# Pre-LN layer on 8 cores: the last two tiles projected ahead of the remaining FFN, transposed by TensorE, the last one finished in column halves

## The chip, the cores and the metric

The kernel runs on the 8 cores of one Trainium2 chip. Each core takes one of the 8 batch entries (4096 tokens of 1024 numbers) and the whole of the weights; the cores exchange nothing and never wait for one another. The metric is the device time of the slowest core, in microseconds (us).

## The reference

One layer with 16 heads, for each of the 8 batch entries:

```
x = x + attn(layernorm(x))
x = x + ffn(layernorm(x))

attn:  q, k, v = y @ W_qkv.T, split in heads of 64
       q = exp(-q*q/2);  k = exp(-k*k/2)
       kv = sum over tokens of k_i v_i;  ksum = sum of k_i
       out = (q @ kv) / (q . ksum + 1e-6);  out @ W_proj.T + b_proj
ffn:   both y and the weight quantised in blocks of 32 columns:
       scale = max|block| / 7.5, value / scale rounded to a grid of 6-bit numbers, times scale
       yd @ wd.T + bias
```

## The kernel before

The tokens of a core form NT = 32 tiles of 128. The first phase (up to about 283 us) computes k and v of all tiles and sums their product; the sum is then merged into the projection weights, so that one projection per tile is left. The second phase, which the change touches at its end, makes q in 64 chunks (q_chunk(i), a strip of 256 tokens by a quarter of the columns) and takes the tiles through these steps:

- TensorE: proj(n, g), L340, two halves g of 512 columns, 8 matmuls each (L353), into the PSUM tensor att.
- VectorE: residual1(n), L557: x + att into x, with the row sums. Releases rs1.
- ScalarE: norm2(n), L628 to L643: six operations from the row sums to the normalised tile in l2. Releases nr2.
- POOL: add_bf(n), L719: adds the FFN bias to x. Releases xf.
- VectorE: quant(...), L490 to L500: block maximum (L492), two small operations on the scales (L494, L496), multiplied and rounded into y8 (L498), multiplied back into xdb as bf16 (L500). The scales lie in the PSUM tensor tr. Releases xq.
- SP: a transposing DMA (L260) from xdb to one of three buffers in ln_tm.
- TensorE: ffn(n, g), L357, two halves of 8 matmuls (L366), into ffp. For n > 0 it waits until VectorE has added tile n - 1.
- VectorE: residual2(n), L565: x + ffp into x (L569). Releases rs2. SP then stores 512 KB (L264).

Each engine works its instructions in program order. The order is written out by hand, as one loop over n on each engine. TensorE does, in round n, q_chunk(2n+4) and q_chunk(2n+5), the halves of proj(n) with the small denominator matmuls between them, and ffn(n - 2). VectorE does residual1(n), quant of tile n - 1, normalise_q for the two chunks (L549) and residual2(n - 2). ScalarE does the exponentials of the chunks and norm2(n). POOL does add_bf(n - 1) and the projection bias of tile n + 3 (L717). SP transposes tile n - 1, stores tile n - 2 and loads tile n + 5. The q chunks end with round 29 and the loads earlier, so in rounds 30 to 33 only proj, ffn and the steps between them are left:

```
for n in range(NT + 2):
...
            if n < NT:
                proj(n, 0)
...
            if n >= 2:
                ffn(n - 2, 0)
                ffn(n - 2, 1)
```

PSUM has mm0 and mm1 (q chunks), att, ffp, kvp2 (denominators) and tr. In the last rounds mm0, mm1 and kvp2 have no work left.

Of the kernel before, what the change touches and what calls it, by code (L numbers as in the profile page):

```python
# [15 lines left out]
D = 1024  # L16
# [6 lines left out]
def build_nc():  # L23
# [55 lines left out]
    tr = pst("tr", [128, 1024], BF16)  # L79
    mm01 = [pst("mm%d" % i, [128, 512], F32) for i in range(2)]  # L80

    att = pst("att", [128, 1024], F32)
    ffp = pst("ffp", [128, 1024], F32)
    mm = [mm01[0][:], mm01[1][:], att[:, 0:512], att[:, 512:1024]]
    kvp = [ffp[:, 0:512], ffp[:, 512:1024], pst("kvp2", [128, 512], F32)[:]]

    cst = sem("cst")
# [40 lines left out]
    xtr = [sem("xtr%d" % i) for i in range(3)]  # L128
    rs2 = sem("rs2")
    xb = sem("xb")  # L130
    xf = sem("xf")
# [46 lines left out]
    def lnz(i):  # L178
        return vt[:, (i % 2) * 1024:(i % 2 + 1) * 1024].bitcast(F32)

    def zb(i):
# [36 lines left out]
    def sync_program(e):  # L218
# [36 lines left out]
        for n in range(1, NT + 3):  # L255
            if n <= NT:
                if n >= 4:
                    e.wait_ge(fmm, 2 * (n - 3))
                e.wait_ge(xq, n)
                e.dma_start_transpose(out=xdT(n - 1).rearrange("p (c i) -> p c i", c=8),  # L260
                                      in_=xds(n - 1)).then_inc(xtr[(n - 1) % 3], 16)
            if 2 <= n < NT + 2:
                e.wait_ge(rs2, n - 1)
                e.dma_start(out=out_d[128 * (n - 2):128 * (n - 1), :],  # L264
                            in_=xs2(n - 2)).then_inc(sto[(n - 2) % 8], 16)
            if n >= 3 and n + 5 < NT:
                e.wait_ge(sto[(n - 3) % 8], 16 * ((n - 3) // 8 + 1))
                load(n + 5, xs2(n + 5), (n + 5) % 8)
        for s in range(8):
            e.wait_ge(sto[s], 16 * (NT // 8))  # L270

    def tensor_program(e):
# [155 lines left out]

        for n in range(NT + 2):
            i = 2 * n + 4  # L430
            if 0 < n and i < 64:
                q_chunk(i)
                q_chunk(i + 1)
            if n < NT:
                proj(n, 0)
            if i < 64:
                den(i)
            if n < NT:
                proj(n, 1)
            if i < 64:  # L440
                den(i + 1)
            if n >= 2:
                ffn(n - 2, 0)
                ffn(n - 2, 1)

    def vector_program(e):
# [123 lines left out]

        for n in range(NT + 2):
            i = 2 * n + 4
            if n < NT:
                residual1(n)
            if 1 <= n <= NT:
                e.wait_ge(nr2, n)
                if n >= 3:
                    e.wait_ge(xtr[n % 3], 16 * (n // 3))
                quant(l2s(n - 1), xds(n - 1), xq, tr[:, 0:192].bitcast(F32))
            if i < 64:  # L580
                normalise_q(i)
                normalise_q(i + 1)
            if n >= 2:
                residual2(n - 2)

    def scalar_program(e):
# [86 lines left out]
        q_exp(5)  # L673
        for n in range(NT + 2):
            i = 2 * n + 4
            if 0 < n and i < 64:
                q_exp(i)
                q_exp(i + 1)
            if i < 64:
                z_exp(i)  # L680
                z_exp(i + 1)
            if n < NT:
                norm2(n)

    def gpsimd_program(e):
# [41 lines left out]
        for n in range(NT + 1):  # L727
            if n >= 1:
                e.wait_ge(qzc, min(2 * n + 6, 64))
                add_bf(n - 1)  # L730
            if n + 3 < NT:
                add_bp(n + 3)

    with nc.Block() as block:
# [44 lines left out]
```

## Time and profile before

| what | value |
|---|---|
| median of 3 runs | 658.51 us (657.71 to 658.87) |
| the profiled execution, its own time | 654.65 us |
| its span on the slowest core, core 7 | 653.1 us |
| spans of the cores 0 to 7 | 644.0, 649.1, 647.8, 652.4, 647.0, 652.0, 647.2, 653.1 us |
| TensorE busy (matmuls) on core 7 | 602.5 us, 92% |
| VectorE, ScalarE, POOL busy on core 7 | 388.6, 368.6, 159.8 us |

All times in the rows are of core 7 of the profiled execution, counted from the start of its span, unless another core is named. Busy time of TensorE is the matmuls' (PE); the loads of its stationary operand are PEld. SPq is the queue of DMA issues of SyncE. "Idle before" is the time for which the engine had nothing to do ahead of a row, with what ended it.

### The profile page before, as it was taken

The numbers are of one execution on the slowest core, as the hardware profiler recorded it, in microseconds if no ns is written. First come the engines' busy times: TensorE is split into PE (matmuls) and PEld (weight loads), VectorE is DVE, ScalarE is ACT, GpSimd is POOL, SyncE is SP. The second block draws the span as 40 slices with busy tenths as digits, with TensorE's granted clock in tenths as the row PEclk, the third lists the DMA queues.
The fourth block names the chain that finished last, engine by engine and source line by source line (L and its number), as shares of the span: only waits on it lengthen the run. The fifth ranks groups of instructions, "written<-read, shape, count | busy, mean of one in ns | idle before, by whom it ended". The sixth has DMA issues, their size and how long they took to land.

```text
span 653.1 us, 10955 instructions; the slowest of 8 cores (644.0 to 653.1 us)
## 1 busy us (share of the span) xinstructions
PE 602.5 (92%) x3520; PEld 334.0 (51%) x3520; DVE 388.6 (60%) x585; ACT 368.6 (56%) x687; POOL 159.8 (24%) x87
## 2 busy tenths in 40 slices
PE   1479999989999999988899999999999999999875
PEld 0235444434444444465566565656565656565532
DVE  4223346646557756454757575757575757575784
ACT  2241333323433334368878787878787878787740
POOL 3000000000000000023252525252525252535250
PEclk9889999989999999999999999999999999999998
DMA  8991378985777765223032535252525252524133
GB/s 170 212 207 39 56 142 134 202 178 107 200 178 167 155 149 142 65 66 129 18 124 86 162 82 161 82 161 83 162 80 163 81 162 82 162 81 129 51 96 130
DMA packets 87945, 82.26 MB, mean 126 GB/s; under 512 B 72656, under 2 KB 72656, under 8 KB 87504
## 3 DMA queue, kind: packets, MB, share of 16 engines
q1 hardware_dynamic: 85296, 70.53, 39.1%
q0 software_dynamic: 2592, 11.01, 10.0%
q8 instruction: 30, 0.49, 0.3%
q14 instruction: 27, 0.22, 0.1%
HBM read 55.57 MB, written 16.78 MB: 111 GB/s over the span
## 4 chain that ended last, share of the span: by engine, by line
PE 81%; DMA 8%; DVE 4%; issue 2%; ACT 1%; DVEq 1%; ACTq 1%; SPq 0%; POOL 0%; POOLq 0%
PE ffp L366 16%; PE att L353 16%; PE mm L315 16%; PE mm L291 15%; PE att L291 14%; DMA xr<-x 5%; DMA lnT<-ln_tm 2%; PE kvp L327 2%; PE ffp L300 1%; DMA ln_tm<-xdb 1%; DVE y L498 1%; DVE xdb L500 1%; DVEq L493 1%; DVEq L467 1%; DVE tr L492 1%
## 5 line engine op out<-in xcount | busy, mean ns | idle before, releaser
L353 PE MATMUL att<-wk_sb,wv_sb 128*128 128x512 bf16 x512 | 120.9, 379 | 3.4 <-DVE wv_sb L549 3.4
L721 POOL TENSOR_TENSOR xr<-xr,kt 128x1024 f32<-128x1024 f32 x32 | 75.3, 2355 | 198.5 <-DVE wv_sb L549 190.4
L366 PE MATMUL ffp<-wd_sb,ln_tm 128*128 128x512 bf16 x512 | 117.0, 382 | 7.3 <-DMA ln_tm<-xdb 5.8
L291 PE MATMUL mm<-wk_sb,lnT 128*128 128x512 bf16 x480 | 113.8, 391 | 7.8 <-DMA lnT<-ln_tm 4.2
L315 PE MATMUL mm<-lnT,wq_sb 128*128 128x256 bf16 x1024 | 117.2, 273 | 0.0
L315 PEld LDWEIGHTS mm<-lnT,wq_sb 128*128 128x128 bf16 x1024 | 100.1, 98 | 17.6
L291 PE MATMUL att<-wv_sb,lnT 128*128 128x512 bf16 x480 | 108.4, 379 | 0.0
L562 DVE SCALAR_TENSOR_TENSOR xr<-att,xr 128x1024 f32<-128x1024 f32 x32 | 39.2, 1225 | 105.3 <-PE att L353 105.3
L484 DVE CAST vt<-att 128x512 bf16<-128x512 f32 x60 | 41.4, 690 | 90.1 <-PE att L291 90.1
L717 POOL TENSOR_TENSOR xr<-xr,kt 128x1024 f32<-128x1024 f32 x32 | 75.5, 2364 | 76.4 <-DMA kt<-bffn 76.4
L590 ACT ACTIVATE lv<-mv,eps 128x1 f32<-128x1 f32 x32 | 9.4, 294 | 130.4 <-DVE mv L468 130.4
L366 PEld LDWEIGHTS ffp<-wd_sb,ln_tm 128*128 128x128 bf16 x512 | 50.1, 98 | 63.6 <-issue 10.8
L291 PEld LDWEIGHTS mm<-wk_sb,lnT 128*128 128x128 bf16 x480 | 47.7, 100 | 68.4 <-issue 16.6
L353 PEld LDWEIGHTS att<-wk_sb,wv_sb 128*128 128x128 bf16 x512 | 49.9, 98 | 51.6 <-issue 4.9
L291 PEld LDWEIGHTS att<-wv_sb,lnT 128*128 128x128 bf16 x480 | 45.8, 98 | 50.0
L622 ACT ACTIVATE vt<-kvp,eps 128x512 f32<-128x512 f32 x64 | 44.0, 687 | 32.1 <-PE kvp L327 31.9
L606 ACT ACTIVATE sqb<-mm 128x512 f32<-128x512 f32 x60 | 34.9, 582 | 27.9 <-PE mm L291 27.9
L614 ACT ACTIVATE sqb<-mm 128x512 f32<-128x512 f32 x64 | 38.1, 595 | 16.7 <-PE mm L315 16.7
L626 ACT ACTIVATE vt<-vt 128x512 bf16<-128x512 f32 x64 | 40.3, 630 | 9.1 <-issue 0.8
L610 ACT ACTIVATE kt<-sqb 128x512 bf16<-128x512 f32 x64 | 40.3, 630 | 7.0 <-issue 0.4
L618 ACT ACTIVATE wv_sb<-sqb 128x512 bf16<-128x512 f32 x64 | 40.3, 630 | 6.0
L569 DVE TENSOR_TENSOR xr<-ffp,xr 128x1024 f32<-128x1024 f32 x32 | 39.0, 1219 | 6.4 <-PE ffp L366 6.4
(77 smaller groups left out, 553.8 us busy)
## 6 DMA issues: line engine op xcount, KB each, us to landing
xr<-x SPq DMA_DIRECT2D x59, 512.0 KB, 4.3
out<-xr SPq DMA_DIRECT2D x32, 512.0 KB, 2.9
l<-wf SPq DMA_DIRECT2D x8, 512.0 KB, 7.2
xr<-x POOLq DMA_DIRECT2D x5, 512.0 KB, 14.3
wv_sb<-wv POOLq DMA_DIRECT2D x2, 1024.0 KB, 25.9
wq_sb<-wq POOLq DMA_DIRECT2D x4, 512.0 KB, 8.8
xr<-wp POOLq DMA_DIRECT2D x4, 512.0 KB, 7.1
wk_sb<-wk POOLq DMA_DIRECT2D x2, 512.0 KB, 11.4
```

What stands on the lines that cost most here:

```text
L291: m = e.matmul(mm[i % 4], lnT_tile(c, n), w_half(w, c, h), start=(c == 0), stop=(c == 7))
L315: m = e.matmul(mm[i % 2][:, 256 * j:256 * (j + 1)], w_cols(wq, c, 128 * (2 * p + j), 128), lnT[:, c * NTOK + st * 256:c * NTOK + (st + 1) ...
L353: m = e.matmul(mm[2 + g], qs(4 * st + c // 2)[:, o:o + 128], w_half(wk, c, g), start=(c == 0), stop=(c == 7))
L366: m = e.matmul(kvp[g], xdT(n)[:, 128 * c:128 * (c + 1)], w_cols(wd, c, 512 * g), start=(c == 0), stop=(c == 7))
L484: e.tensor_copy(vts(n)[:, 520 * h:520 * (h + 1)].rearrange("p (b k) -> p b k", k=130)[:, :, 0:128], mm[group_no[("v", h, n)] % 4].rearrang ...
L562: e.scalar_tensor_tensor(x, att[:], 1.0, x, ALU.mult, ALU.add, accum_out=rsum[:, q:q + 1]).then_inc(rs1, 1)
L610: e.activation(kts(n)[:, 512 * h:512 * (h + 1)], sqs(k), AF.Exp, scale=-0.5).then_inc(kex, 1)
L618: e.activation(qs(i), sqs(i), AF.Exp, scale=-0.5).then_inc(qex, 1)
L622: e.activation(lnz(i), kvp[2], AF.Ln, bias=eps6[:]).then_inc(zln, 1)
L626: e.activation(zb(i), lnz(i), AF.Exp, scale=-1.0).then_inc(zex, 1)
L717: e.tensor_tensor(xs2(n), xs2(n), bp_bc, ALU.add).then_inc(xb, 1)
L721: e.tensor_tensor(xs2(n), xs2(n), bf_bc, ALU.add).then_inc(xf, 1)
```

## The change

On TensorE rounds 30 and 31 are written out: both halves of proj(30), the first half of ffn(28), proj(31), the second half of ffn(28), then ffn(29) to ffn(31). Tiles 30 and 31 are no longer transposed by a DMA, but by eight TensorE transposes each, into kvp2 (named trl), which ScalarE then copies to the ln_tm buffer (evict_last). For tile 31 these are two groups of four column blocks. Each tile of the tail gets a PSUM tensor of its own: 28 and 31 ffp, 29 mm01 (mm0 and mm1 as one tensor), 30 att. The FFN results of tiles 28 and 29 are copied by ScalarE from PSUM to a part of vt (copy_ffn) and added to x by POOL instead of VectorE. VectorE quantises tile 31 in two column halves (the maximum and scales still for the whole tile) and adds its result in two halves, each of which SP stores by itself.

```
@@ -77,12 +77,18 @@
     wpv = xr[:, 4 * D:8 * D].bitcast(BF16)
 
     tr = pst("tr", [128, 1024], BF16)
-    mm01 = [pst("mm%d" % i, [128, 512], F32) for i in range(2)]
+    mm01 = pst("mm01", [128, 1024], F32)
 
     att = pst("att", [128, 1024], F32)
     ffp = pst("ffp", [128, 1024], F32)
-    mm = [mm01[0][:], mm01[1][:], att[:, 0:512], att[:, 512:1024]]
+    mm = [mm01[:, 0:512], mm01[:, 512:1024], att[:, 0:512], att[:, 512:1024]]
     kvp = [ffp[:, 0:512], ffp[:, 512:1024], pst("kvp2", [128, 512], F32)[:]]
+
+
+    trl = kvp[2].bitcast(BF16)
+
+    def ffo(n):
+        return mm01[:] if n == NT - 3 else att[:] if n == NT - 2 else ffp[:]
 
     cst = sem("cst")
     iot = sem("iot")
...
@@ -177,6 +188,10 @@
 
     def lnz(i):
         return vt[:, (i % 2) * 1024:(i % 2 + 1) * 1024].bitcast(F32)
+
+
+    def ffc(n):
+        return vt[:, (n % 2) * 2048:(n % 2 + 1) * 2048].bitcast(F32)
 
     def zb(i):
         return vt[:, 2048 + (i % 2) * 512:2048 + (i % 2 + 1) * 512]
@@ -253,21 +268,31 @@
 
 
         for n in range(1, NT + 3):
-            if n <= NT:
+            if n <= NT - 2:
                 if n >= 4:
                     e.wait_ge(fmm, 2 * (n - 3))
                 e.wait_ge(xq, n)
                 e.dma_start_transpose(out=xdT(n - 1).rearrange("p (c i) -> p c i", c=8),
                                       in_=xds(n - 1)).then_inc(xtr[(n - 1) % 3], 16)
-            if 2 <= n < NT + 2:
+            if 2 <= n < NT - 2:
                 e.wait_ge(rs2, n - 1)
                 e.dma_start(out=out_d[128 * (n - 2):128 * (n - 1), :],
                             in_=xs2(n - 2)).then_inc(sto[(n - 2) % 8], 16)
             if n >= 3 and n + 5 < NT:
                 e.wait_ge(sto[(n - 3) % 8], 16 * ((n - 3) // 8 + 1))
                 load(n + 5, xs2(n + 5), (n + 5) % 8)
+        for n in range(NT - 4, NT - 2):
+            e.wait_ge(rsp, n - NT + 5)
+            e.dma_start(out=out_d[128 * n:128 * (n + 1), :], in_=xs2(n)).then_inc(sto[n % 8], 16)
+        e.wait_ge(rs2, NT - 3)
+        e.dma_start(out=out_d[128 * (NT - 2):128 * (NT - 1), :],
+                    in_=xs2(NT - 2)).then_inc(sto[6], 16)
+        for h in range(2):
+            e.wait_ge(rs2, NT - 2 + h)
+            e.dma_start(out=out_d[128 * (NT - 1):128 * NT, 512 * h:512 * (h + 1)],
+                        in_=xs2(NT - 1)[:, 512 * h:512 * (h + 1)]).then_inc(sto[7], 16)
         for s in range(8):
-            e.wait_ge(sto[s], 16 * (NT // 8))
+            e.wait_ge(sto[s], 16 * (NT // 8) + (16 if s == 7 else 0))
 
     def tensor_program(e):
         def transposes(src, use):
@@ -426,22 +451,61 @@
 
 
 
-        for n in range(NT + 2):
+        for n in range(NT - 2):
             i = 2 * n + 4
-            if 0 < n and i < 64:
+            if n > 0:
                 q_chunk(i)
                 q_chunk(i + 1)
-            if n < NT:
-                proj(n, 0)
-            if i < 64:
-                den(i)
-            if n < NT:
-                proj(n, 1)
-            if i < 64:
-                den(i + 1)
+            proj(n, 0)
+            den(i)
+            proj(n, 1)
+            den(i + 1)
             if n >= 2:
                 ffn(n - 2, 0)
                 ffn(n - 2, 1)
+
+
+        def ffn_half(n, g, cs):
+            for c in cs:
+                m = e.matmul(ffo(n)[:, 512 * g:512 * (g + 1)], xdT(n)[:, 128 * c:128 * (c + 1)],
+                             w_cols(wd, c, 512 * g), start=(c == 0), stop=(c == 7))
+            if 7 in cs:
+                m.then_inc(fmm, 1)
+
+        def tail_transposes(n, cs):
+            for c in cs:
+                m = e.transpose(trl[:, 128 * c:128 * (c + 1)], xds(n)[:, 128 * c:128 * (c + 1)], ident[:])
+            m.then_inc(ttl, 1)
+
+        p, q = NT - 2, NT - 1
+        proj(p, 0)
+        proj(p, 1)
+        ffn(NT - 4, 0)
+        proj(q, 0)
+        proj(q, 1)
+        ffn(NT - 4, 1)
+        e.wait_ge(xtr[(NT - 3) % 3], 16 * ((NT - 3) // 3 + 1))
+        e.wait_ge(qsq, 64)
+        ffn_half(NT - 3, 0, range(8))
+        ffn_half(NT - 3, 1, range(8))
+        e.wait_ge(xq, p + 1)
+        e.wait_ge(zln, 64)
+        tail_transposes(p, range(8))
+        e.wait_ge(rs1, NT)
+        e.wait_ge(tel, 1)
+        ffn_half(p, 0, range(8))
+        e.wait_ge(xqh, 1)
+        tail_transposes(q, range(4))
+        ffn_half(p, 1, range(8))
+        e.wait_ge(xqh, 2)
+        e.wait_ge(tel, 2)
+        tail_transposes(q, range(4, 8))
+        e.wait_ge(fcp, 1)
+        ffn_half(q, 0, range(4))
+        ffn_half(q, 1, range(4))
+        e.wait_ge(tel, 3)
+        ffn_half(q, 0, range(4, 8))
+        ffn_half(q, 1, range(4, 8))
 
     def vector_program(e):
         e.memset(eps5[:], 1e-5)
@@ -568,11 +632,10 @@
             e.wait_ge(fmm, 2 * n + 2)
             e.tensor_tensor(x, ffp[:], x, ALU.add).then_inc(rs2, 1)
 
-        for n in range(NT + 2):
+        for n in range(NT):
             i = 2 * n + 4
-            if n < NT:
-                residual1(n)
-            if 1 <= n <= NT:
+            residual1(n)
+            if n >= 1:
                 e.wait_ge(nr2, n)
                 if n >= 3:
                     e.wait_ge(xtr[n % 3], 16 * (n // 3))
@@ -580,8 +643,38 @@
             if i < 64:
                 normalise_q(i)
                 normalise_q(i + 1)
-            if n >= 2:
+            if 2 <= n < NT - 2:
                 residual2(n - 2)
+
+
+        n = NT - 1
+        t = tr[:, 0:192].bitcast(F32)
+        am, s6, inv = t[:, 0:32], t[:, 32:64], t[:, 64:96]
+        e.wait_ge(nr2, NT)
+        e.tensor_reduce(am, blk(l2s(n)), AX.X, ALU.max, apply_absolute_value=True)
+        e.drain()
+        e.tensor_scalar(s6, am, 64.0 / 7.5, 64e-30, ALU.mult, ALU.max)
+        e.drain()
+        e.reciprocal(inv, s6)
+        e.drain()
+        e.wait_ge(xtr[(n - 2) % 3], 16 * ((n - 2) // 3 + 1))
+        for h in range(2):
+            o, b = 512 * h, 16 * h
+            e.tensor_tensor(blk(y8[:, o:o + 512]), blk(l2s(n)[:, o:o + 512]),
+                            inv[:, b:b + 16].broadcast_to([128, 16, 32]), ALU.mult, saturate=False)
+            e.drain()
+            e.tensor_tensor(blk(xds(n)[:, o:o + 512]), blk(y8[:, o:o + 512]),
+                            s6[:, b:b + 16].broadcast_to([128, 16, 32]), ALU.mult).then_inc(xqh, 1)
+        x = xs2(n - 1)
+        e.wait_ge(xf, n)
+        e.wait_ge(fmm, 2 * n)
+        e.tensor_tensor(x, ffo(n - 1), x, ALU.add).then_inc(rs2, 1)
+        x = xs2(n)
+        e.wait_ge(xf, NT)
+        for h in range(2):
+            e.wait_ge(fmm, 2 * n + 1 + h)
+            e.tensor_tensor(x[:, 512 * h:512 * (h + 1)], ffo(n)[:, 512 * h:512 * (h + 1)],
+                            x[:, 512 * h:512 * (h + 1)], ALU.add).then_inc(rs2, 1)
 
     def scalar_program(e):
         def rstd1(n):
@@ -671,7 +764,7 @@
                 e.activation(w_half(wk, i // 2, 1), (mm[3] if i % 4 == 1 else kvp[1]), AF.Copy,
                              bias=0.0).then_inc(mca, 1)
         q_exp(5)
-        for n in range(NT + 2):
+        for n in range(NT):
             i = 2 * n + 4
             if 0 < n and i < 64:
                 q_exp(i)
@@ -679,8 +772,22 @@
             if i < 64:
                 z_exp(i)
                 z_exp(i + 1)
-            if n < NT:
-                norm2(n)
+            norm2(n)
+
+        def copy_ffn(n):
+            e.wait_ge(fmm, 2 * n + 2)
+            e.activation(ffc(n), ffo(n), AF.Copy, bias=0.0).then_inc(fcp, 1)
+
+        def evict_last(n, o, width, k):
+            e.wait_ge(ttl, k)
+            e.activation(xdT(n)[:, o:o + width], trl[:, o:o + width], AF.Copy, bias=0.0).then_inc(tel, 1)
+
+        e.wait_ge(qzc, 64)
+        copy_ffn(NT - 4)
+        evict_last(NT - 2, 0, D, 1)
+        copy_ffn(NT - 3)
+        evict_last(NT - 1, 0, 512, 2)
+        evict_last(NT - 1, 512, 512, 3)
 
     def gpsimd_program(e):
         e.iota(ident[:].bitcast(I16), [[-1, 128]], base=0, channel_multiplier=1,
@@ -730,6 +837,10 @@
                 add_bf(n - 1)
             if n + 3 < NT:
                 add_bp(n + 3)
+        e.drain()
+        for n in range(NT - 4, NT - 2):
+            e.wait_ge(fcp, n - NT + 5)
+            e.tensor_tensor(xs2(n), xs2(n), ffc(n), ALU.add).then_inc(rsp, 1)
 
     with nc.Block() as block:
         block.sync(sync_program)
```

## Rows read from the trace of the kernel before

**Rows 1.** The page's chain that ended last: share of the span by engine.

```profile
PE 81%; DMA 8%; DVE 4%; issue 2%; ACT 1%; DVEq 1%; ACTq 1%; SPq 0%; POOL 0%; POOLq 0%
```

**Rows 2.** The chain in order of time, 615 to 653 us: start, duration, what.

```profile
619.14 3.41 DMA ln_tm<-xdb
...
622.80 3.61 PE ffp L366 x16
...
635.74 2.78 DMA ln_tm<-xdb
...
638.77 4.92 PE ffp L366 x16
...
648.88 1.23 DVE xr L569
```

**Rows 3.** Timeline from 626 us: start, duration, instruction, [idle before <- releaser].

```profile
626.25 3.62 PE L353 MATMUL att<-wk_sb,wv_sb 128*128 128x512 bf16 x16
...
628.25 1.22 SPq L260 DMA_TRANSPOSE ln_tm<-xdb  x1
...
629.97 1.23 DVE L562 SCALAR_TENSOR_TENSOR xr<-att,xr 128x1024 f32<-128x1024 f32 x1 [0.67 <-PE att L353]
...
631.25 3.61 PE L366 MATMUL ffp<-wd_sb,ln_tm 128*128 128x512 bf16 x16 [1.39 <-DMA ln_tm<-xdb]
...
633.93 1.24 ACT L643 ACTIVATE l<-xr,nb,rstd 128x1024 f32<-128x1024 f32 x1
634.43 1.22 DVE L500 TENSOR_TENSOR xdb<-y,tr 128x1024 bf16<-128x1024 fp8e4 x1
635.31 2.35 POOL L721 TENSOR_TENSOR xr<-xr,kt 128x1024 f32<-128x1024 f32 x1 [4.95 <-ACT l L643]
635.57 1.22 DVE L569 TENSOR_TENSOR xr<-ffp,xr 128x1024 f32<-128x1024 f32 x1
...
636.71 1.22 DVE L492 TENSOR_REDUCE tr<-l 128x32 f32<-128x1024 f32 x1
...
638.72 1.22 DVE L498 TENSOR_TENSOR y<-l,tr 128x1024 fp8e4<-128x1024 f32 x1
...
645.15 3.61 PE L366 MATMUL ffp<-wd_sb,ln_tm 128*128 128x512 bf16 x16 [1.48 <-DVE xr L569]
```

**Rows 4.** Windows (busy time per engine, TensorE's granted clock, DMA), and two weight loads.

```profile
630.00:635.00 5.00, 3.61 (x16) 1.49 (x16) 4.70 (x7) 3.30 (x7) 0.37 (x1) 1.00 0.38 127
...
638.70:641.00 2.30, 2.23 (x6) 0.87 (x7) 2.21 (x2) 0.00 (x0) 0.00 (x0) 0.50 0.32 126
...
640.00 0.15 PEld L366 LDWEIGHTS ffp<-wd_sb,ln_tm 128*128 128x128 bf16 x1 [0.28 <-issue]
...
640.43 0.15 PEld L366 LDWEIGHTS ffp<-wd_sb,ln_tm 128*128 128x128 bf16 x1 [0.28 <-issue]
```

**Rows 5.** Single operations: transposes (timeline), then by line with ns min/median/max or mean.

```profile
10.57 1.01 PE L277 MATMUL tr<-ident,ln_tm 128*128 128x128 bf16 x8 [10.57 <-DVE ln_tm L477]
...
285.86 0.61 PE L277 MATMUL tr<-ident,xdb 128*128 128x128 bf16 x8
...
L596 ACT ACTIVATE xdb<-tr x1: 1006/1006/1006, 287.3 to 287.3; 128x1024 bf16<-128x1024 bf16 x1
...
L484 DVE CAST vt<-att 128x512 bf16<-128x512 f32 x60 | 41.4, 690 | 90.1 <-PE att L291 90.1
...
L549 DVE TENSOR_TENSOR wv_sb<-wv_sb,vt x64: 417/419/1369, 291.0 to 619.3; 128x512 bf16<-128x512 bf16 x64
```

**Rows 6.** The 32 stores of L264, and the window behind the last add.

```profile
DMA to landing us min/median/max: 2.6/2.9/4.9
...
650.00:653.10 3.10, 0.00 (x0) 0.00 (x0) 0.10 (x1) 0.00 (x0) 0.00 (x0) 0.77 0.42 169
```

**Rows 7.** Timeline of core 0 and of core 5: the FFN of tile 30.

```profile
630.58 3.40 PE L366 MATMUL ffp<-wd_sb,ln_tm 128*128 128x512 bf16 x15 [4.05 <-DMA ln_tm<-xdb]
...
636.42 6.18 PE L366 MATMUL ffp<-wd_sb,ln_tm 128*128 128x512 bf16 x16 [3.89 <-DMA ln_tm<-xdb]
```

More of the change, by code:

```diff
@@ L129, in build_nc @@
     rs2 = sem("rs2")
+    xqh = sem("xqh")
+    ttl = sem("ttl")
+    tel = sem("tel")
+    fcp = sem("fcp")
+    rsp = sem("rsp")
     xb = sem("xb")
```

## The prediction

> **What bounds the kernel now.** I read the page's chain first, then the chain of the last 38 us in order of time, then the timeline there, then the windows with the clock, then single operations. The page says TensorE: 81% of the chain [rows 1]. Core 7, the slowest, ends differently. From 616.8 on TensorE has only 96 matmuls left, some 21 us at their usual pace, and the chain runs through hand-overs of a tile from one engine to the next [rows 2]. The reader is to see two transposing DMAs in it (3.41 and 2.78 us), the FFN of tile 30 stretched to 4.92 us, and, in the timeline, an FFN of tile 31 that waits for nothing but VectorE's add of tile 30, because both tiles use the PSUM tensor ffp (1.48 us, [rows 3]).
>
> The timeline shows what each hand-over waits for [rows 3]. Tile 31's first residual starts at 629.97, when its projection ends. ScalarE's norm of tile 31 then lasts until 635.17, VectorE's quantisation of tile 30 until 635.65. TensorE starts the FFN of tile 29 at 631.25, bound by the landing of the DMA issued at 628.25, ends it at 634.86, and is idle until 638.77. There the clock is 0.50, its lower level of 1.2 GHz: weight loads, one for each matmul, follow at 0.427 us [rows 4], against (626.25 - 622.80)/16 = 0.216 us [rows 2, 3]. So tile 30's FFN pays 4.92 - 3.61 = 1.3 us for the idle time before it. No core waits for another, so the sum for the slowest core is the sum for the metric.
>
> **The change part by part.** I rebuild core 7's tail on its own time axis. Up to 622.80 nothing moves: the wait for normalise_q, ffn(27), proj(30) and the landing that releases ffn(28) are the same.
>
> Projection of tile 31 ahead of the second half of ffn(28): one half is eight matmuls, 8 x 0.216 = 1.73 us, so the projection starts at 624.53 and ends at 628.15 (3.62 us, [rows 3]) instead of 629.87. It needs residual1(30), done a microsecond earlier in the old order too. VectorE is just free then: it ended tile 29's quantisation right before the DMA issue of 628.25, and the add of tile 28 that stood behind it is gone from VectorE. So the residual of tile 31 starts at 628.25, 1.72 us earlier. Norm of tile 31: done 633.45. Quantisation of tile 30: done 633.93.
>
> FFN of tile 29: its input still comes by DMA, its output now goes to mm01, which is free. It starts at 631.25 and feeds TensorE until 634.70. The 0.77 us by which tile 30's quantisation is ready earlier is therefore slack. If that DMA came 1 us later, everything behind it would.
>
> Eight transposes on TensorE in place of the DMA: the same operation from the same tensor took 0.61 us for eight [rows 5], so they end at 635.31. ScalarE's eviction of 1024 bf16 columns took 1.01 us [rows 5]: 635.37 to 636.40. Together 1.75 us from TensorE's last FFN matmul, where a DMA of 2.78 us and its issue stood [rows 2]. The Trainium skill (TensorE: Matmul & The Clock Gate, Part 4: PE-mode transpose) has the full clock not engage for transposes; the row at 285.86, in the middle of full-speed matmuls, contradicts it for their duration, as eight at 10.57, behind idle time, took 1.01 us [rows 5]. By the page, the 16 new transposes, all on the path, would cost 0.8 us more.
>
> From 636.45 TensorE has work without a break: ffn(30) half 0 to 638.18, four transposes (0.23) to 638.41, half 1 to 640.13, four transposes to 640.36, 16 matmuls of tile 31, the last result at 640.36 + 3.61 = 643.97. What hides the rest must be ready at each point:
> - Tile 31 quantised in halves. Reduction from 633.95, first multiply at 635.95 (2.01 us later, as before: 636.71 to 638.72). Each half operation is costed at 0.69 us, by the 512-column VectorE row of 690 ns [rows 5]; plain halving would give 0.61. Halves ready at 637.4 and 638.8, needed at 638.18 and 640.13.
> - ScalarE: copy of ffn(28), 1.02 us by the same eviction row, from 633.5 to 634.55, ahead of the eviction wanted at 635.31 (0.8 us to spare; without the spare it would lie on the path in full). Copy of ffn(29) 636.45 to 637.5. Evictions of 512 columns, 0.6 us (half of 1.01 would be 0.5, VectorE's 512 columns from PSUM took 0.69), at 638.6 and 640.6; TensorE needs them at 640.13 and 642.09. All four slacks are 0.8 to 0.9 us.
> - POOL: bias add of tile 31 from 633.6, then two new adds of 2.35 us, to 638.3 and 640.7. Behind them wait SP's stores of tiles 28 and 29, and behind those the stores of 30 (ready 641.6) and 31. One microsecond spare for tile 30, four for tile 31. SP itself loses two transposing DMAs, whose issue takes 1.22 us each, and gains one store.
>
> End: the add of the last half starts 0.09 us after the last matmul, as at 648.88, lasts 0.69 us and ends at 644.75, against 650.11 now. From there to the end of the span 3.0 us pass now, 2.6 of them the store's landing [rows 6]. The half store was never run. Bounds: half of the shortest landing, 1.3 us, and the longest landing seen, 4.9 us. In the last 3.1 us the DMA engines were busy for 0.42 x 3.1 = 1.3 us for one 512 KB store [rows 6], half of that is 0.65; I take 0.5 off, since rows of half the length move less well, so 2.5 us. The span becomes 647.3; 0.2 us for hand-overs not seen gives **647.5, 5.6 us less than 653.1**. The same by terms, from the end of ffn(29) at 634.86, which neither version moves: the wait before ffn(30) 3.91 to 1.59 us (-2.3, of which the swapped projection gives 1.0, since without it the quantised tile comes at 635.65); ffn(30) with two groups of four transposes in and behind it 4.9 to 3.9 (-1.0: the low clock's 1.3 less 0.3); the wait for the add of tile 30 1.48 to 0 (-1.5); the last add -0.6; the last store -0.5; +0.2 as said. That is -5.7, and I take -5.6.
>
> The profiled execution took 654.65 us, 1.5 more than its span and 3.9 less than the median 658.51 of the runs shown. The edit touches a tail that every execution has, so I take 5.6 off the median: **652.9**. The other cores' ffn(30) took from 3.40 us (core 0, where the clock did not fall) to 6.18 us (core 5) [rows 7]; if the slowest core is one like core 5, 1.3 us more is won.
>
> **The rivals.**
> A. The clock falls once in the new tail too. For it: it fell in the old one, and TensorE idles 1.2 us before ffn(29) and 1.3 us after the transposes. Against: idle stretches of 1.39 and 1.48 us in the old tail left it at 1.00 or the FFN behind them at 3.61 us [rows 3, 4]; the fall came with one of 3.9. One fall costs 1.3 to 2.6 us [rows 2, 7]: 654.2 to 655.5.
> B. The last stores pile up: five within 7 us where there were two. For: a landing of 4.9 us stands in the rows. Against: 1.3 us of DMA work for each whole one. Price up to 4.9 - 2.6 = 2.3: 655.2.
> C. VectorE is held up by POOL, which now adds tiles 28 and 29 while VectorE quantises tile 31. For: normalise_q went from 0.42 to 1.37 us beside POOL's adds at the start of this stage [rows 5]. Against: the add with one input in PSUM kept 1.22 us at 635.57 with POOL busy all that time [rows 3], and the scales of the quantisation lie in PSUM. If all four half operations lost 0.95 us, the second half would be ready at 642.6 instead of 640.13: 2.4 us, 655.3. The Trainium skill (SBUF — State Buffer, Who interferes with whom) names two SBUF inputs as the condition for such a conflict and would rule it out here.
> D. Slower: TensorE stays at 1.2 GHz in the tail. It idles before and after ffn(29), runs only 0.4 us of transposes between, and then each matmul costs 0.211 us more. With the 48 matmuls of ffn(29) to ffn(31) that is 10.1 us, 4.5 us slower than now, 663.0. It decides from 5.6/0.211 = 27 slow matmuls on. For it: the 0.50 at 638.70. Against: in the old tail the low level lasted 1.3/0.211 = 6 to 2.6/0.211 = 12 matmuls and ended while TensorE worked [rows 2, 7].
> E. The change does not do what it says: one new wait, such as an eviction or the POOL add behind a copy, sits on the path for all that is gained; 658.5. All slacks would have to be wrong by microseconds.
>
> **How the numbers follow.** Forecast 0.72, A 0.10, B 0.06, C 0.05, E 0.04, D 0.03. The range takes in A, B and C, 655.5, and one more microsecond for the median's own movement (the three runs span 1.2 us), so 656.5; downwards the larger clock loss won back (1.3), the bound of the half store (0.8) and a little of the movement, so 650.5. Faster by over 0.2% (1.3 us, about what a measurement of this kernel can tell from no change): 0.93; within: 0.04; slower: 0.03.
>
> **What would show it.** In the new profile: the residual of tile 31 at once behind tile 29's quantisation, 3.0 us before the start of ffn(29) (now 1.3); ffn(29) unmoved; no idle time of TensorE over 1.5 us behind it; weight loads at 0.216 us and clock 1.00 to the last matmul; 9.1 us from the end of ffn(29) to the last matmul (13.9 now); the end of the span 2.5 us after VectorE's last add. Wrong, if TensorE waits on ScalarE for over 1.5 us, if the clock row shows 0.50 behind 635, if a landing of the last half is over 3 us, or if a half operation of VectorE takes over 0.75 us.

## The result and the profile after

The changed kernel's median is 649.31 us (6 runs) against 658.28 us (6 runs) before, ratio 0.9889, 95% interval 0.9845 to 0.9933. Measured again later beside the kernel before it was 651.23 us (7 runs) against 656.29 us (14 runs), ratio 0.9912, 0.9881 to 0.9943. The ratios are taken from fast runs alone and so differ from those of the medians, in which three far slower executions still stand (683.93 us before, 764.95 us changed, 732.75 us of the last kernel below). Both intervals lie below 1: it is faster, by about 1%. The forecast was 652.9 us, its range 650.5 to 656.5. The first ratio, taken of the 658.51 us known at the time, gives 651.2 us, and this and the second median lie in the range; the first median lies 1.2 us below it. One term of the sum was nevertheless wrong by over a microsecond.

A quieter measure than the slowest core's time is used below. The **tail** is the time from the first matmul of ffn(28) to the end of a core's span, mean over the 8 cores of one profile. It was 30.74 us before (29.6 to 31.6) and is 25.90 us now (25.8 to 26.0), 4.8 us less. It splits into the time up to the end of VectorE's last add, 27.73 to 22.09 us (-5.6), and the time from there to the end of the span, 3.01 to 3.80 us (+0.8). Every run also lists the spans of all cores; their mean fell from 650.4 us (14 runs) to 645.5 us (6 runs) in the second measurement, by 4.9 us, which agrees with the tail's gain. It is good to about 1 us: the changed kernel's six runs of the first measurement have a mean of 644.6 us. What the medians show beyond the tail's gain I put down to the chance of which core is last, and in which run; no run shows this by itself.

The changed kernel's slowest core is core 6. First its timeline (start, duration, instruction, idle time before it), the lines that answer to [rows 3]:

```profile
622.56 1.89 PE L391 MATMUL ffp<-wd_sb,ln_tm 128*128 128x512 bf16 x8 [0.48 <-DMA ln_tm<-xdb]
...
624.28 3.62 PE L378 MATMUL att<-wk_sb,wv_sb 128*128 128x512 bf16 x16
...
628.01 1.23 DVE L626 SCALAR_TENSOR_TENSOR xr<-att,xr 128x1024 f32<-128x1024 f32 x1
628.08 1.23 SPq L275 DMA_TRANSPOSE ln_tm<-xdb  x1
...
631.03 3.61 PE L470 MATMUL mm<-wd_sb,ln_tm 128*128 128x512 bf16 x16 [1.41 <-DMA ln_tm<-xdb]
...
634.48 0.61 PE L477 MATMUL kvp<-ident,xdb 128*128 128x128 bf16 x8
...
635.19 1.02 ACT L783 ACTIVATE ln_tm<-kvp 128x1024 bf16<-128x1024 bf16 x1 [1.08 <-PE kvp L477]
...
636.36 1.89 PE L470 MATMUL att<-wd_sb,ln_tm 128*128 128x512 bf16 x8 [1.26 <-ACT ln_tm L783]
...
638.08 0.39 PE L477 MATMUL kvp<-ident,xdb 128*128 128x128 bf16 x4
...
640.26 3.62 PE L470 MATMUL ffp<-wd_sb,ln_tm 128*128 128x512 bf16 x16
...
643.98 0.69 DVE L676 TENSOR_TENSOR xr<-ffp,xr 128x512 f32<-128x512 f32 x1 [0.17 <-PE ffp L470]
```

The reader is to see that the residual of tile 31 starts at once behind the quantisation of tile 29 (whose DMA is issued at 628.08), that TensorE is idle for 1.41 us ahead of ffn(29) (1.39 before) and for 1.26 us behind the transposes, and that from 636.36 it works to the end with nothing slow in it: half an FFN takes 1.89 us on all eight cores (1.67 where a profile lacks one matmul). The chain of waits in order of time, against [rows 2], has no DMA behind 631 any more:

```profile
634.65 0.46 PE kvp L477 x8
...
635.19 1.03 ACT ln_tm L783
...
636.36 1.89 PE att L470 x8
638.25 0.22 PE kvp L477 x4
638.47 1.73 PE att L470 x8
640.20 0.22 PE kvp L477 x4
640.42 3.47 PE ffp L470 x16
```

Then the part that came otherwise: POOL and SP's queue in the timeline, and POOL's drain (by line, with its duration in ns and its start):

```profile
633.35 2.35 POOL L828 TENSOR_TENSOR xr<-xr,kt 128x1024 f32<-128x1024 f32 x1 [3.18 <-ACT l L736]
637.41 4.66 POOL L843 TENSOR_TENSOR xr<-xr,vt 128x1024 f32<-128x1024 f32 x2 [1.71 <-ACT vt L779]
...
639.83 2.64 SPq L286 DMA_DIRECT2D out<-xr  x2
...
642.59 0.35 SPq L288 DMA_DIRECT2D out<-xr  x1
...
643.89 1.21 SPq L292 DMA_DIRECT2D out<-xr  x2
```

```profile
L840 POOLq DRAIN  x1: 3931/3931/3931, 633.3 to 633.3; - x1
```

POOL's bias add ends at 635.70, its next add starts at 637.41, a gap of 1.70 to 1.71 us on all eight cores. The view names ScalarE's copy (L779) as the releaser, but the copy that the add needs, that of tile 28, was done at 634.11; it is the drain, which ends at 637.25. So the stores of tiles 28 and 29 are issued at 639.83 and 642.1, counted from the first matmul of ffn(28) 1.7 us later than in my sum. The store of tile 30, whose add ends at 641.53, stands behind that of tile 29 in SP's order and is issued at 642.59. The windows (in the last three columns: clock, share of the DMA engines' time, GB/s) show the consequence, against the single store of [rows 6]:

```profile
642.00:643.00 1.00, 1.00 (x6) 0.47 (x5) 0.00 (x0) 0.00 (x0) 0.06 (x1) 1.00 0.08 29
643.00:644.00 1.00, 0.87 (x5) 0.20 (x2) 0.71 (x2) 0.00 (x0) 0.00 (x0) 1.00 1.00 401
644.00:645.00 1.00, 0.00 (x0) 0.00 (x0) 0.67 (x1) 0.00 (x0) 0.00 (x0) 1.00 1.00 401
645.00:646.00 1.00, 0.00 (x0) 0.00 (x0) 0.00 (x0) 0.00 (x0) 0.00 (x0) 1.00 0.99 371
646.00:647.00 1.00, 0.00 (x0) 0.00 (x0) 0.00 (x0) 0.00 (x0) 0.00 (x0) 1.00 0.95 363
```

From 643 to 647 the 16 DMA engines are busy almost without a gap, with the 1.5 MB of tiles 29, 30 and 31. The two half stores land 3.3 us after their issue, where my sum had about 2.1. A landing of over 3 us was one of the signs of being wrong that the prediction named.

### The profile page after: what moved, and what is told of

Its sections match the earlier page's. It is cut to its first block, busy times and chain, and to the rows that moved or that the text cites. A ratio compares the mean times of both kernels' runs of the same rounds, so it can differ in the third digit from the quotient of the medians.

```text
span 648.4 us, 11003 instructions; the slowest of 8 cores (642.1 to 648.4 us)
## 1 busy us (share of the span) xinstructions
PE 599.6 (92%) x3536; PEld 333.9 (52%) x3536; DVE 385.5 (59%) x586; ACT 372.2 (57%) x692; POOL 164.6 (25%) x89
## 4 chain that ended last, share of the span: by engine, by line
PE 83%; DMA 8%; DVE 3%; issue 2%; ACT 1%; DVEq 1%; ACTq 1%; POOL 0%; SPq 0%; POOLq 0%
PE att L378 16%; PE mm L340 16%; PE mm L316 15%; PE att L316 15%; PE ffp L391 14%; DMA xr<-x 5%; DMA lnT<-ln_tm 3%; PE kvp L352 2%; PE ffp L325 2%; DVE y L562 1%; PE att L470 1%; PE mm L470 1%; PE ffp L470 1%; PE kvp L325 1%; DVE tr L556 1%
## 5 line engine op out<-in xcount | busy, mean ns | idle before, releaser
L391 PE MATMUL ffp<-wd_sb,ln_tm 128*128 128x512 bf16 x464 | 105.0, 379 | 0.5 <-DMA ln_tm<-xdb 0.5
L391 PEld LDWEIGHTS ffp<-wd_sb,ln_tm 128*128 128x128 bf16 x464 | 45.3, 98 | 49.5 <-issue 0.9
L736 ACT ACTIVATE l<-xr,nb,rstd 128x1024 f32<-128x1024 f32 x32 | 39.7, 1241 | 2.2
## 6 DMA issues: line engine op xcount, KB each, us to landing
wv_sb<-wv POOLq DMA_DIRECT2D x2, 1024.0 KB, 24.7
```

Source lines behind the costliest of these rows:

```text
L391: m = e.matmul(kvp[g], xdT(n)[:, 128 * c:128 * (c + 1)], w_cols(wd, c, 512 * g), start=(c == 0), stop=(c == 7))
L736: e.activation(l2s(n), xs2(n), AF.Identity, bias=nb[:, q:q + 1], scale=rstd[:, q:q + 1]).then_inc(nr2, 1)
```

## The experiments

**Why the last store lands late.** Four kernels. The theory: the stores pile up behind POOL. The rival: a store of half rows is slow by itself.

```
-        e.drain()
         for n in range(NT - 4, NT - 2):
+            e.wait_ge(xf, n + 1)
             e.wait_ge(fcp, n - NT + 5)
             e.tensor_tensor(xs2(n), xs2(n), ffc(n), ALU.add).then_inc(rsp, 1)
```

> The changed kernel, with POOL's drain ahead of its two new adds replaced by waits on POOL's own count of bias adds. 'Tail' is the time from the first matmul of ffn(28) to the end of the span, mean of the 8 cores: 30.7 us before, 25.9 changed. Theory (the stores pile up, because POOL's adds come late): the drain lasts 1.6 us beyond the bias add, so both adds start 1.6 us earlier, tile 29's store is issued 1.6 us earlier, the DMA engines are free sooner and from VectorE's last add to the end of the span it takes 3.0 instead of 3.7 us; tail 25.2. Rival (a store of half rows is slow by itself): the 3.7 us stay, tail 25.9.

Measured: tail 25.16 us, 3.07 us behind the last add (2.8 to 3.0 on six cores, 3.3 and 3.7 on the other two). POOL goes on at once, and the DMA engines have a pause before the last two halves (core 2, timeline and windows):

```profile
633.63 2.35 POOL L828 TENSOR_TENSOR xr<-xr,kt 128x1024 f32<-128x1024 f32 x1 [3.19 <-ACT l L736]
635.94 4.66 POOL L843 TENSOR_TENSOR xr<-xr,vt 128x1024 f32<-128x1024 f32 x2
```

```profile
644.00:645.00 1.00, 0.14 (x1) 0.00 (x0) 0.76 (x2) 0.00 (x0) 0.00 (x0) 1.00 0.08 31
645.00:646.00 1.00, 0.00 (x0) 0.00 (x0) 0.00 (x0) 0.00 (x0) 0.00 (x0) 1.00 0.82 303
```

The second kernel leaves the stores out:

```
         for n in range(NT - 4, NT - 2):
             e.wait_ge(rsp, n - NT + 5)
-            e.dma_start(out=out_d[128 * n:128 * (n + 1), :], in_=xs2(n)).then_inc(sto[n % 8], 16)
...
         for s in range(8):
-            e.wait_ge(sto[s], 16 * (NT // 8) + (16 if s == 7 else 0))
+            e.wait_ge(sto[s], 16 * (NT // 8) + (16 if s == 7 else -16 if s in (4, 5) else 0))
```

> The changed kernel without the stores of tiles 28 and 29 (these rows of the output are left out). Pile-up theory: the last half store lands in 2.2 us or less after its issue, from VectorE's last add to the end of the span 2.6 us instead of 3.7, tail 24.8. Rival (half rows slow by themselves): landing stays at 3.3, tail 25.9.

Measured: tail 24.79 us, 2.68 us behind the last add, the halves landing in 2.0 to 2.4 us on all cores. The third is the kernel before with the one part alone:

```
+            if n == NT + 1:
+                for h in range(2):
+                    e.wait_ge(rs2, NT + h)
+                    e.dma_start(out=out_d[...512 * h:512 * (h + 1)], in_=...)
...
+        for h in range(2):
+            e.wait_ge(fmm, 2 * NT - 1 + h)
+            e.tensor_tensor(x[:, 512 * h:...], ffp[:, 512 * h:...], x[:, 512 * h:...], ALU.add)
```

> The kernel before, with one part of the change alone: tile 31's FFN result added in two column halves by VectorE and stored in two halves. Pile-up theory: with no other store near, each half lands in about 2.2 us; the last add ends 0.55 us earlier and what follows takes 2.5 instead of 3.0 us: tail 1.0 us shorter than before's, 29.7. Rival (half rows slow by themselves): landing 3.3, what follows takes 3.7, tail 30.8, no gain.

Measured: tail 29.81 us; what follows the last add takes 2.43 instead of 3.01 us. The add itself ends at 27.38 us on average, against 27.73, but the clock fell differently in the two profiles; on one core without a fall in each it is 25.9 against 26.45, the 0.55 expected. The landing of the halves (by line, core 3):

```profile
L265 SPq DMA_DIRECT2D out<-xr x2: 332/332/332, 651.3 to 653.0; - x2
...
DMA to landing us min/median/max: 2.0/2.0/2.0
```

So half a store saves 0.6 us, nearly my 0.5, when nothing else is under way. The rival is out. The steps from 3.80 us behind the last add are 0.7 for the drain, 0.4 more for the two stores, and 0.25 down to 2.43. The fourth tries a remedy: no drain, and the add of tile 29 on VectorE instead of a copy by ScalarE and an add by POOL:

```
+        x = xs2(n - 2)
+        e.wait_ge(xf, n - 1)
+        e.wait_ge(fmm, 2 * n - 2)
+        e.tensor_tensor(x, ffo(n - 2), x, ALU.add).then_inc(rs2, 1)
...
-        copy_ffn(NT - 3)
...
-        e.drain()
-        for n in range(NT - 4, NT - 2):
+        for n in range(NT - 4, NT - 3):
+            e.wait_ge(xf, n + 1)
```

> The changed kernel, without the drain as above, and tile 29 added by VectorE straight from PSUM in the 1.8 us for which it is idle behind tile 31's quantisation, so that ScalarE's copy of it and POOL's second add go. Pile-up theory: store 28 is issued about 1.6 us earlier, store 29 at 639.8 instead of 642.1 (core 6's axis), the last three stores have the DMA engines alone; from the last add to the end 2.6 us, tail 24.8. Rival (half rows slow by themselves): tail 25.9. If VectorE's extra add delays tile 30's add, the last add comes later than 22.1 us after the first matmul of ffn(28).

Measured: tail 25.07 us, 2.97 us behind the last add, which still ends at 22.1 us. VectorE had the room, but the gain over the kernel without the drain is 0.1 us, not the 0.4 expected. Why the last landing does not come down to the 2.6 us is open. Work of the DMA engines does not explain it: on core 1 they were busy for 0.05 of the time from 639.0 to 639.5, right ahead of the two halves, which still landed in 2.6 and 2.7 us. Nor do the whole store of tile 30 and the halves 0.9 us apart, since the kernel without two stores has both and took 2.68 us.

**What each part of the change is worth.** One part undone in each; all else as in the changed kernel.

```
         ffn(NT - 4, 0)
-        proj(q, 0)
-        proj(q, 1)
         ffn(NT - 4, 1)
+        proj(q, 0)
+        proj(q, 1)
```

> The changed kernel with both halves of ffn(28) ahead of proj(31), as in the kernel before. Changed: tail 25.9 us, mean of the cores; last add ends 22.1 us after the first matmul of ffn(28). My sum for the swap: tile 30's quantisation comes 1.7 us later, of which 0.8 is slack, so the transposes of tile 30 and everything on TensorE behind them come 1.0 us later and the last add ends at 23.1. Pile-up theory on top: norm, bias add and so POOL's adds of tiles 28 and 29 come 1.7 us later, the DMA engines start the last three stores 1.7 us later, tail 27.6. If the stores did not matter, tail 26.9.

Measured: the last add ends at 23.3 us on four cores, near the 23.1 expected, and at 24.8 to 25.0 on the other four. There the clock fell, after TensorE had been idle for 1.04 us, had done eight transposes, and had been idle for another 1.26 us (core 1, timeline and window). The four cores that kept the clock had the same idle times, so these alone do not decide it:

```profile
630.93 0.61 PE L477 MATMUL kvp<-ident,xdb 128*128 128x128 bf16 x8 [1.04 <-DVE xdb L564]
632.80 3.49 PE L470 MATMUL att<-wd_sb,ln_tm 128*128 128x512 bf16 x8 [1.26 <-ACT ln_tm L783]
```

```profile
632.00:636.40 4.40, 3.60 (x13) 1.44 (x14) 3.11 (x6) 1.57 (x2) 2.70 (x2) 0.61 0.02 4
```

The tail is 27.84 us on average, and 27.5 to 27.7 on the cores without the fall, as the pile-up theory had it: TensorE's 1.2 us come out as 1.7, and what follows the last add takes 4.2 to 4.4 us there. That this is because POOL's adds and so the stores come later is the theory's reason; only its number was tested. The swap is worth 1.9 us, not the 1.0 of my terms.

Tile 30 transposed by a DMA from SP's queue again:

```
-            if n <= NT - 2:
+            if n <= NT - 1:
...
-        tail_transposes(p, range(8))
         e.wait_ge(rs1, NT)
-        e.wait_ge(tel, 1)
+        e.wait_ge(xtr[p % 3], 16 * (p // 3 + 1))
```

> The changed kernel with tile 30 transposed by the DMA, as before (tile 31 still by TensorE). Theory: in the new order tile 30's quantised values are there before TensorE ends ffn(29), so the DMA is issued at 2.8 us behind the first matmul of ffn(29), lands 2.7 us later, and ffn(30) starts 0.35 us later than in the changed kernel; tail 26.2. Rival (my reading of the old trace, where a DMA of 2.8 us stood in full on the path and TensorE's transposes save 1.0 us): tail 26.9. Rival (the clock falls, since TensorE is now idle for 2.1 us instead of 1.4): ffn(30) takes 1.3 to 2.6 us more than 3.9 on at least some cores and the clock row shows 0.50; tail 27.5 or more.

Measured: ffn(30) starts 0.3 us later and the last add ends at 22.4 us on six cores, with tails of 25.8 to 26.1 us, mean 25.92; on two the clock fell for a while behind idle times of 2.22 and 2.07 us, and the last add ends at 24.1. The other six cores kept it through 1.97 to 2.19 us. Mean tail 26.13. Where the clock holds, transposing tile 30 on TensorE thus takes 0.3 us off the last add and next to nothing off the tail (25.92 against 25.90). The 0.2 us of the mean come from the two cores where the clock fell: its use is to keep TensorE's pause short.

Tile 31 whole: its quantisation, transposes, eviction, add and store once each over 1024 columns, not twice over 512 (the loop over the halves gone in each engine's part):

```
-        for h in range(2):
...
```

> The changed kernel with tile 31 in one piece: quantised, transposed (eight at once), evicted, added and stored whole. Theory: TensorE waits for the eviction of 1024 columns between ffn(30) and ffn(31), 1.4 us, and the whole add takes 0.53 more than a half, so the last add ends 1.9 us later, 24.0 us after the first matmul of ffn(28); but the stores of 28 to 30 are then through, and what follows the last add takes 3.0 instead of 3.8: tail 27.0. If the halves gain nothing (rival), tail 25.9.

Measured: last add at 24.06 us, as expected, tail 27.49, 0.5 us over the theory. The end takes 3.42 us, not 3.0: the last store lands in 3.0 to 3.1 us, against 2.6 on core 7 before, although the DMA engines had nothing to do for a microsecond ahead of it (share 0.00 from 638 to 639 on core 1). So this is no pile-up on the DMA engines, and its cause is open. The halves are worth 1.6 us.

ffn(30) in the PSUM tensor of tile 31, and so ffn(31) behind tile 30's add:

```
-        return mm01[:] if n == NT - 3 else att[:] if n == NT - 2 else ffp[:]
+        return mm01[:] if n == NT - 3 else ffp[:]
...
         e.wait_ge(tel, 1)
+        e.wait_ge(fcp, 1)
...
-        e.wait_ge(fcp, 1)
+        e.wait_ge(rs2, NT - 3)
```

> The changed kernel with tiles 30 and 31 both in the PSUM tensor ffp, so that ffn(31) waits for VectorE's add of tile 30 as before. Theory: ffn(31) starts 1.36 us later (add of 1.22 us and its hand-overs), the last add ends at 23.5 instead of 22.1 us; what follows it shortens from 3.8 to 3.0, because the last stores come further apart: tail 26.5. If the stores did not matter (rival), tail 27.3.

Measured: last add at 23.63 us, tail 26.55, 2.93 us behind the add. The PSUM tensor of its own takes 1.5 us off TensorE's path, and 0.65 us off the tail: the rest is lost again behind the last add (3.80 against 2.93 us).

**The clock.** The kernel before, kept busy:

```
+            if n == NT:
+                e.wait_ge(zln, 64)
+                for k in range(16):
+                    e.matmul(kvp[2], ident[:], w_cols(wd, k % 8, 0), ...)
```

> The kernel before, with 16 matmuls of no use (into kvp2, read by nobody) on TensorE between ffn(29) and ffn(30), where it is idle for 3.9 us. Theory (the idle time makes the clock fall, and this costs 0 to 2.6 us, 1.7 on average over the cores): ffn(30) takes 3.61 us on all eight cores, their tails are alike at 29.0 to 29.2, mean 29.1 against 30.7. Rival (the slow matmuls of tile 30 come from something else, such as the DMA beside them): ffn(30) still takes 5 to 6 us on some cores and the tail stays at 30.7.

Measured: ffn(30) takes 3.61 us on all eight cores, so the idle time is what slowed it. But the tail is 29.4 to 29.5 us on three cores only and 31.1 to 31.2 on the other five, mean 30.52. ffn(31), now ready to run earlier, waits 1.97 to 1.99 us for its DMA on all eight cores, and on five of them the clock then falls (timeline of core 0, then its window, then core 1, which kept the clock):

```profile
640.53 3.61 PE L366 MATMUL ffp<-wd_sb,ln_tm 128*128 128x512 bf16 x16 [0.40 <-DMA ln_tm<-xdb]
646.11 5.30 PE L366 MATMUL ffp<-wd_sb,ln_tm 128*128 128x512 bf16 x16 [1.97 <-DMA ln_tm<-xdb]
```

```profile
648.00:650.00 2.00, 2.00 (x6) 0.76 (x5) 0.00 (x0) 0.00 (x0) 0.00 (x0) 0.50 0.00 0
```

```profile
642.05 3.61 PE L366 MATMUL ffp<-wd_sb,ln_tm 128*128 128x512 bf16 x16 [1.99 <-DMA ln_tm<-xdb]
```

The theory held for tile 30, and its tail of 29.1 us was reached by no core: I had not asked what ffn(31) waits for once the slow matmuls are gone.

**Again, and better.** The changed kernel and two others, timed beside the kernel before.

> The changed kernel as it is, timed again beside the kernel before. The tail is 4.8 us shorter in the traces (30.7 to 25.9), on average over the cores. Theory: what the slowest core gains is this, ratio 0.993, and the 7.3 us of the first measurement hold some 2 us of chance. Rival (the slowest core gains more than the average, 7 us or over, for a reason that the traces do not show): ratio 0.989 or below again.

Measured: ratio 0.9912 (0.9881 to 0.9943), tail 25.90 again, mean of the spans 4.9 us less. The theory's 0.993 lies inside the interval and the rival's 0.989 as well; the spans (4.9 us here, 5.8 with the changed kernel's first runs) speak for the theory.

> The same kernel as the experiment in which VectorE adds tile 29 and POOL does not drain, now timed. Tail 25.1 as seen there, 0.8 us shorter than the changed kernel's: ratio to the kernel before 0.1% below the changed kernel's, which is within what a measurement can tell. Its first single time, 653.8 us, came from a core that was late before the tail; by theory the median lies at the changed kernel's or 1 us below.

Measured: median 649.57 us, ratio 0.9895 (0.9854 to 0.9935), tail 25.07, mean of the spans 643.9 us (6 runs). The interval holds the changed kernel's ratio.

The last kernel is a version beyond the changed one: tile 29 transposed by TensorE too and evicted by ScalarE, with tile 29's and 30's evictions ahead of the copy of tile 28, on top of the remedy above (no drain, the add of tile 29 on VectorE):

```
         proj(q, 1)
+        e.wait_ge(xq, NT - 2)
+        e.wait_ge(zln, 64)
+        tail_transposes(NT - 3, range(8))
         ffn(NT - 4, 1)
-        e.wait_ge(xtr[(NT - 3) % 3], 16 * ((NT - 3) // 3 + 1))
+        e.wait_ge(tel, 1)
...
+        e.wait_ge(fmm, 2 * (NT - 5))
+        evict_last(NT - 3, 0, D, 1)
+        norm2(NT - 1)
+        evict_last(NT - 2, 0, D, 2)
         e.wait_ge(qzc, 64)
         copy_ffn(NT - 4)
-        evict_last(NT - 2, 0, D, 1)
```

> An attempt at a better kernel: as the experiment with tile 29 added by VectorE and no drain, and tile 29 transposed by TensorE as well, between proj(31) and the second half of ffn(28), evicted by ScalarE ahead of tile 31's norm. Theory (ffn(29) is bound by the DMA's landing, so the 0.8 us of slack behind it can be had): ffn(29) starts 0.8 us earlier, ffn(30) 0.75 us earlier, the last add ends 21.4 us after the first matmul of ffn(28) (22.1 changed), what follows takes 2.9 us; tail 24.3. If the norm of tile 31, 0.5 us later on ScalarE, is what binds (rival), the last add ends at 22.0 or later, tail 25.0. Time 1.5 us below the changed kernel's.

Measured: last add at 21.56 us, tail 24.27 (24.0 to 24.4 on seven cores, 25.1 on one), 1.6 us less than the changed kernel. ffn(29) no longer waits (core 3, timeline):

```profile
631.88 0.61 PE L480 MATMUL kvp<-ident,xdb 128*128 128x128 bf16 x8 [0.33 <-DVE xdb L569]
632.32 1.89 PE L394 MATMUL ffp<-wd_sb,ln_tm 128*128 128x512 bf16 x8
...
634.05 3.62 PE L473 MATMUL mm<-wd_sb,ln_tm 128*128 128x512 bf16 x16
637.50 0.61 PE L480 MATMUL kvp<-ident,xdb 128*128 128x128 bf16 x8
...
639.38 1.89 PE L473 MATMUL att<-wd_sb,ln_tm 128*128 128x512 bf16 x8 [1.26 <-ACT ln_tm L793]
```

Its median is 650.74 us, ratio 0.9906 (0.9873 to 0.9939). By the time of the slowest core it cannot be told from the changed kernel, and the 1.5 us forecast for the time are not shown. The spans hint at a gain: their mean is 643.5 us over 8 runs, against 645.5 over 6 for the changed kernel (644.6 in its first six) and 650.4 over 14 for the one before. They do not tell it from the kernel ahead of it (643.9). By the tail it is the shortest version tried.

## Why the prediction was right, and where it missed

Counted from the first matmul of ffn(28), predicted and measured on core 6: residual of tile 31 at 5.45 and 5.45 us; ffn(29) at 8.45 and 8.47; transposes of tile 30 at 11.90 and 11.92; eviction at 12.57 and 12.63; ffn(30) at 13.65 and 13.80; ffn(31) at 17.56 and 17.70; end of the last add at 21.95 and 22.11; end of the span at 24.7 and 25.8. TensorE's path was right to 0.16 us, and the eviction was the only wait on it behind ffn(29).

- **Transposes.** Eight took 0.61 us, as in the row from the middle of full-speed matmuls [rows 5]. The Trainium skill (TensorE: Matmul & The Clock Gate, Part 4: PE-mode transpose) would have made them slower; the trace after decides for the row here as well.
- **The half operations.** VectorE's took 0.69 us, as costed, beside POOL's adds too: rival C did not come. That VectorE's second operand lies in PSUM was the reason given; no run moved it, so the reason is argued.
- **The low clock (A, D).** It did not fall on any core in either profile of the changed kernel. That it lengthened ffn(30) by 1.3 us on core 7 and by 1.7 on average is shown by ffn(30) at 3.61 us in the kept-busy kernel. The old tail lost less by it. Where no fall came, on core 0 before and on three cores of the kept-busy kernel, the last add ends at 26.5 us, against 27.3 on core 7 and 27.7 on average, so the fall cost the tail 0.8 and 1.3 us. The rest was hidden behind tile 31's DMA, for which ffn(31) otherwise waits 1.98 us instead of 1.48 for the add. My terms book 1.3 for the clock and 1.5 for the add; their sum holds, since the change takes that DMA away too, but not the split. Against A I argued that only an idle stretch of 3.9 us went with a fall. That was too safe: 2.0 to 2.2 us were enough on some cores in two experiments. The line of core 0 before:

```profile
635.95 3.61 PE L366 MATMUL ffp<-wd_sb,ln_tm 128*128 128x512 bf16 x16 [1.98 <-DMA ln_tm<-xdb]
```

- **The failed step** is in the paragraph on POOL and the one on the end. It had two new adds "to 638.3 and 640.7", without the drain ahead of them, which the diff shows and which I costed at nothing; it took 1.55 us beyond the bias add. I kept the slack of POOL against the issue of the last store (four microseconds) and not against the DMA engines' work: 1.5 MB at 363 to 401 GB/s is 4.0 us, counted from the store of tile 29. The end took 3.8 us and not 2.5. That was rival B, given 0.06; it came at 1.3 us of the 2.3 that I had as its upper price. Of these, 0.7 are the drain's and 0.4 the other part of having the stores of tiles 28 and 29 so late: the kernel without the drain gets 0.7 back, the one without two stores 1.1. Even behind a pause of the DMA engines the half stores landed some 0.3 us later than with no other store near (2.3 to 2.6 us on six cores without the drain, against 2.0 to 2.4), which the sum of bytes does not explain.
- **The terms.** The swap was put at 1.0 and is worth 1.9 us (stores and, on half the cores, the clock); the add of tile 30 off the path was put at 1.5, took 1.5 off TensorE, and 0.65 off the tail; replacing the DMA of tile 30 was credited with the other 1.3 of the 2.3 us of that wait, and undone by itself costs 0.2, and nothing where the clock holds. Parts undone one at a time need not add up to the whole.
- **The amount.** I took 5.6 us off; the tail gained 4.8 on average and the spans 4.9. Like for like it is less: core 7's tail of 30.3 us, from which I reckoned, became 25.8 to 26.0, 4.3 to 4.5 less, and the average gains more because other cores had lost more to the clock. The medians moved by 9.0 and 5.1 us; the ratios stand for 7.3 and 5.8 us, with intervals that hold both 5.6 and 4.8. That the first ratio gives 651.2 us, below my 652.9, although the tail gave less than I took off, is luck.

## What to carry to other kernels

At the end of a kernel, sum the bytes of all stores still to be issued and place them on the DMA engines like any other work: a path shortened on TensorE gives back what the stores then wait for. A drain is an instruction with a duration (1.55 us beyond the add here); a wait on the count of the same engine's earlier results took its place at no cost. And a step moved off the path can still set the time through the pause that it leaves on TensorE: the gain must be read over all cores, since the clock fell on some of them only.

## What was not expected of the hardware

- POOL's drain behind an add of 2.35 us lasted 1.55 us beyond it; replaced by a wait on POOL's own semaphore, the next add started without a gap (635.94 behind 633.63 + 2.35).
- TensorE's clock fell to 0.50 behind idle stretches of only 1.97 to 1.99 us on five of eight cores in one kernel, and behind 2.07 and 2.22 us on two of eight in another, while the other cores of both kept it through stretches as long, and [rows 7] have a core that kept it through 4.05 us (the profile lacks one matmul at 2.22 and at 4.05, so these may be 0.2 us shorter). What decides between cores is not shown. Stretches up to 1.74 us, which stand ahead of proj(30)'s last matmuls on every core, never went with a fall in the last 40 us of these profiles, except where two came close together with only eight transposes between (1.04 and 1.26 us, four of eight cores).
- A store of 256 KB in rows of 2 KB landed in 2.0 us, one of 512 KB in 2.6 us; with 1.5 MB of stores in a row the DMA engines stayed busy at 363 to 401 GB/s and the last half store landed in 3.3 us.
- The last store of a kernel landed in 3.0 to 3.1 us instead of 2.6 with idle DMA engines ahead of it, in the kernel with tile 31 whole. The cause is open.
